# GpSimd weighs each batch when its own factors are there; masks, stores and a tile's scores stand elsewhere

## The edit

It touches five things, all in the order of the work.

1. `weigh(p)` waits for the factors of batch 0, multiplies, and only then waits for those of batch 1; before, it waited once for both. In pair 1, PARTS is 1 in place of 2: one more sum of halves, and two products fewer in `weighted_inputs`.
2. The eight calls of `mask_turned` and `cheb_weights` leave the place before and after `row_factors(1)` and stand after row blocks 5 and 6. In pair 2 the maxima are cut otherwise: three, not four, ahead of `row_factors`, none between `other_factor` and the five `relation_add`; the last gap has three in place of two.
3. TensorE runs `weighted_inputs`, `turn_factors` and `other_factor` one after another ahead of row block 4.
4. In pair 0, rows 1 to 7 take all 16 products with at_hi first, after a wait for ScalarE's high parts alone, and the 8 with at_lo last, after the wait for VectorE's low parts. `save_at(4)` and `save_at(5)` no longer stand after the first half of pair 1 but, with 6 and 7, behind `weigh(2)`.
5. In the first hop of pair 0, VectorE runs `scores(19)` ahead of the eight `low(0, 0, ib)`, `scores(20)` behind them; before, both stood behind.

```diff
--- before.py
+++ after.py
@@ -368,7 +368,7 @@
         order = [kinds[:u + 1].count(kinds[u]) for u in range(len(kinds))]
 
 
-        PARTS = (1, 2, 2, 2)
+        PARTS = (1, 1, 2, 2)
 
 
         HOP_TILES = {0: (3, 4), 1: (5, 6), 2: (7,), 4: (8, 9), 5: (10, 11), 6: (12, 13), 7: (14, 15)}
@@ -689,9 +689,19 @@
 
             def relation_hop(p, ib, blocks=range(NB)):
 
+                b = bank("row", p, ib) if 0 in blocks else place["row", p, ib] % RING
                 if p == 0:
+                    pe.wait_ge(hi_done, 2 * ib + 2)
+                    for jb in blocks:
+                        for v in (v_hi, v_lo):
+                            nc.tensor.matmul(ring[:, b, 0:S * D], at_hi[:, jb, ib * P:(ib + 1) * P],
+                                             v[:, jb, :, :].rearrange("p s d -> p (s d)"),
+                                             start=(jb == 0 and v is v_hi), stop=False)
                     pe.wait_ge(freed["d"], order[place["at", ib, 1]])
-                b = bank("row", p, ib) if 0 in blocks else place["row", p, ib] % RING
+                    for jb in blocks:
+                        nc.tensor.matmul(ring[:, b, 0:S * D], at_lo[:, jb, ib * P:(ib + 1) * P],
+                                         v_hi[:, jb, :, :].rearrange("p s d -> p (s d)"), start=False, stop=False)
+                    return
                 for jb in blocks:
                     for n, (a, v) in enumerate(((at_hi, v_hi), (at_hi, v_lo), (at_lo, v_hi))):
                         nc.tensor.matmul(ring[:, b, 0:S * D], a[:, jb, ib * P:(ib + 1) * P],
@@ -916,11 +926,10 @@
                 first_hop(p)
                 for ib in range(1, 4):
                     relation_hop(p, ib)
+                weighted_inputs(p)
                 turn_factors(p)
-                relation_hop(p, 4, range(3))
-                weighted_inputs(p)
                 other_factor(p)
-                relation_hop(p, 4, range(3, NB - 1))
+                relation_hop(p, 4, range(NB - 1))
                 for ib in range(4):
                     rank_one(p, ib)
                 relation_hop(p, 4, range(NB - 1, NB))
@@ -1611,17 +1620,14 @@
             for p in range(1, PAIRS):
                 value_low(p)
                 if p == 1:
-                    for jb in range(NB - 1):
-                        mask_turned(jb)
                     row_factors(p)
                     other_factor(p)
-                    mask_turned(NB - 1)
                 elif p == PAIRS - 2:
-                    maximum(0, 3, 7)
+                    maximum(0, 3, 6)
                     row_factors(p)
+                    maximum(0, 6, 7)
+                    other_factor(p)
                     maximum(0, 7, NB)
-                    other_factor(p)
-                    maximum(1, 0, 1)
                 else:
                     maximum(S, 0, 5)
                     row_factors(p)
@@ -1634,15 +1640,20 @@
                     relation_stats(p, ib)
                 relation(p, 5)
                 if p == 1:
-                    cheb_weights()
+                    for jb in range(5):
+                        mask_turned(jb)
                 elif p == PAIRS - 2:
-                    maximum(1, 1, 4)
+                    maximum(1, 0, 3)
                 else:
                     maximum(S, 7, NB)
                     maximum(S + 1, 0, 2)
                 relation(p, 6)
+                if p == 1:
+                    for jb in range(5, NB):
+                        mask_turned(jb)
+                    cheb_weights()
                 if p == PAIRS - 2:
-                    maximum(1, 4, 6)
+                    maximum(1, 3, 5)
                 if p == PAIRS - 1:
                     maximum(S + 1, 2, 3)
                     block_low(0)
@@ -1650,7 +1661,7 @@
                 if p == 1:
                     maximum(0, 0, 3)
                 elif p == PAIRS - 2:
-                    maximum(1, 6, NB)
+                    maximum(1, 5, NB)
                 else:
                     maximum(S + 1, 3, 4)
             scores(0)
@@ -1681,10 +1692,12 @@
             for p in range(PAIRS):
                 more = p + 1 < PAIRS
                 base = S * NB * (p + 1)
+                if p == 0:
+                    scores(base + HOP_TILES[0][0])
                 for ib in range(NB):
                     low(p, 0, ib)
                 if more:
-                    for t in HOP_TILES[0]:
+                    for t in HOP_TILES[0][p == 0:]:
                         scores(base + t)
                 else:
                     x_low(0)
@@ -1826,9 +1839,9 @@
                                    square_out(u, k).bitcast(F32)).then_inc(sq_saved[u % 2], 16)
 
             def weigh(p):
-                pool.wait_ge(freed["d"], order[place["v", p, S - 1, 2]])
                 part = weighted(p)
                 for s in range(S):
+                    pool.wait_ge(freed["d"], order[place["v", p, s, 2]])
                     last = tt(part[:, s, :, :], pair_of(p)[:, :, s, :], s_j[:, :, s, :].to_broadcast([P, NB, D]), ALU.mult)
                 n = NB
                 while n > PARTS[p]:
@@ -1862,8 +1875,11 @@
                     roots0(p, half)
                     if half == 1 and p + 1 < PAIRS:
                         weigh(p + 1)
-                    if p < 2:
-                        for jb in range(4 * p + 2 * half, 4 * p + 2 * half + 2):
+                    if p == 0:
+                        save_at(2 * half)
+                        save_at(2 * half + 1)
+                    if p == 1 and half == 1:
+                        for jb in range(4, NB):
                             save_at(jb)
                 if p == PAIRS - 2:
```

## The program it belongs to

```python
x = _layernorm(x + _L0_gnn_ref(x, adj, g_w, g_b, weight, bias))       # relation layer
x = _layernorm(x + _L1_gnn_ref(x, adj, w, a_src, a_dst))              # attention, masked by adj > 0
x = _layernorm(x + _L2_gnn_ref(x, adj, adj, Theta1, bias))            # Chebyshev hops with adj
x = _layernorm(x + _L3_gnn_ref(x, adj, adj, weight_1))                # powers of adj

def _L0_gnn_ref(inputs, relation, g_w, g_b, weight, bias):
    sj = inputs @ w_j
    si = inputs @ w_i
    res = si[:, :, None] + sj[:, None, :] + relation[None] * w_r + g_b
    agg = jnp.einsum('bij,bjd->bid', res, inputs)
    return agg @ weight + bias
```

## Where the time went without the edit

| what | value |
|---|---|
| median of 3 runs | 858.44 us (857.66 to 859.82) |
| the profiled execution, its own time | 858.02 us |
| its span, first to last instruction | 856.2 us |
| PE busy | 837.0 us (98%), 5987 products |
| PEld busy | 777.5 us (91%) |
| DVE busy | 556.2 us (65%) |
| ACT busy | 293.4 us (34%) |
| POOL busy | 193.9 us (23%) |
| granted clock of TensorE | 0.999 of full speed |

### Profiler output for the unedited kernel

How to read it: one execution, slowest core, us unless ns; L and a number is a source line. 1 busy time by engine, 2 the same in 40 slices (tenths; PEclk the granted TensorE clock), 3 DMA queues, 4 the chain that set the end, 5 groups by cost and what they waited for, 6 DMA issues and landing times.

```text
span 856.2 us, 14801 instructions
## 1 busy us (share of the span) xinstructions
PE 837.0 (98%) x5987; PEld 777.5 (91%) x5987; DVE 556.2 (65%) x1394; ACT 293.4 (34%) x633; POOL 193.9 (23%) x246
## 2 busy tenths in 40 slices
PE   8999999999999999999999999999999999999996
PEld 8898889889888889999999999999988888888885
DVE  4574788999999976787678767642434244335555
ACT  6162626463251442325442544332132133210000
POOL 4255436251232520231023102210110000002222
PEclk9999999999999999999999999999999999999999
DMA  7534133265657793200210000000930000590123
GB/s 266 138 115 172 76 124 125 75 221 183 241 198 267 247 303 119 75 2 1 75 52 24 1 1 2 22 2 4 291 100 1 0 2 0 130 255 10 36 64 98
DMA packets 80563, 88.08 MB, mean 103 GB/s; under 512 B 3728, under 2 KB 68304, under 8 KB 79472
## 3 DMA queue, kind: packets, MB, share of 16 engines
q1 hardware_dynamic: 70144, 53.32, 21.0%
q0 software_dynamic: 9632, 33.69, 11.1%
q10 hardware_dynamic: 720, 0.13, 0.1%
HBM read 54.53 MB, written 32.60 MB: 102 GB/s over the span
## 4 chain that ended last, share of the span: by engine, by line
PE 68%; DVE 19%; ACT 5%; POOL 4%; DMA 2%; issue 2%; POOLq 0%; DVEq 0%; SPq 0%; ACTq 0%
PE ring L799 16%; PE ring L823 10%; PE ring L860 10%; PE att L748 9%; PE ring L697 6%; DVE r_plain L1440 4%; DVE r_plain L1443 4%; PE ring L768 4%; PE ring L762 3%; DVE unwanted_plain L1421 3%; POOL r_plain L1832 2%; POOL r_plain L1837 2%; PE ring L835 2%; PE ring L846 2%; PE ring L724 2%
## 5 line engine op out<-in xcount | busy, mean ns | idle before, releaser
L799 PE MATMUL ring<-r,at_hi 128*128 128x256 f32 x1024 | 191.4, 287 | 0.0
L799 PEld LDWEIGHTS ring<-r,at_hi 128*128 128x128 f32 x1024 | 158.4, 191 | 0.0
L799 PE MATMUL ring<-r,at_lo 128*128 128x256 f32 x512 | 144.5, 282 | 0.0
L748 PE MATMUL att<-h_ext_plain,r_plain 128*128 128x129 f32 x1024 | 122.5, 276 | 3.2 <-ACT r_plain L1117 2.9
L748 PEld LDWEIGHTS att<-h_ext_plain,r_plain 128*128 128x128 f32 x1024 | 118.3, 192 | 5.1 <-ACT r_plain L1117 4.7
L1117 ACT ACTIVATE r_plain<-r_plain,e_d 128x1024 f32<-128x1024 f32 x64 | 73.4, 1151 | 104.3 <-DVE r_plain L1443 104.3
L799 PEld LDWEIGHTS ring<-r,at_lo 128*128 128x128 f32 x512 | 97.5, 190 | 0.0
L1753 POOL TENSOR_TENSOR neg_m<-mv,minus_t 128x8 f32<-128x8 f32 x24 | 13.6, 566 | 340.2 <-DVE mv L1470 172.1
L1421 DVE CUSTOM_DVE_ANT_0 unwanted_plain<-r_plain 128x1024 bf16<-128x1024 bf16 x64 | 89.5, 1398 | 1.2
L697 PE MATMUL ring<-r,at_hi 128*128 128x256 f32 x448 | 83.6, 287 | 0.7 <-DVE at_lo L1368 0.7
L823 PE MATMUL ring<-at_hi,r 128*128 128x512 f32 x256 | 82.2, 395 | 0.4
(11 more groups left out here) (172 smaller groups left out, 1468.7 us busy)
## 6 DMA issues: line engine op xcount, KB each, us to landing
r_plain<-shift_row SPq DMA_DIRECT2D x8, 1024.0 KB, 4.9
plain_kept<-r POOLq DMA_DIRECT2D x16, 512.0 KB, 4.9
square_kept<-r POOLq DMA_DIRECT2D x32, 256.0 KB, 4.2
r_plain<-in_adj_dram SPq DMA_DIRECT2D x8, 512.0 KB, 9.2
transposed_kept<-at_hi POOLq DMA_DIRECT2D x8, 512.0 KB, 4.4
transposed_kept<-at_lo POOLq DMA_DIRECT2D x8, 512.0 KB, 5.1
r_plain<-dst_row SPq DMA_DIRECT2D x8, 512.0 KB, 3.9
r_plain<-in_adj_dram POOLq DMA_DIRECT2D x8, 512.0 KB, 5.7
```

The lines of the kernel that those rows point to most:

```text
L748: last = nc.tensor.matmul(att[:, k0, k * (D + 1):(k + 1) * (D + 1)], pt(g)[:, (b0 + k) * P:(b0 + k + 1) * P], h_ext[:, b % S, jb, :], star ...
L799: nc.tensor.matmul(ring[:, b, 0:S * D], a[:, jb, ib * P:(ib + 1) * P], z(hop, lo)[:, jb, :], start=(jb == 0 and n == 0), stop=False)
```

## On the chip

Change in run time: -0.97%.

The change made the kernel faster: 850.13 us (median, 848.94 to 852.00) against 858.6 for the kernel before beside it, ratio 0.9903 with a 95% interval from 0.9879 to 0.9926. Measured a second time it had 849.19 us and 0.9884 (0.9869 to 0.9899). The forecast was 850.2, and faster.

The account below looks back on a forecast made before the run. TensorE, busy 837.0 of 856.2 us, bounds the kernel, so only its short waits can be won. Six terms sum to 7.65 us, about 8 with small waits: 858.4 - 8.0 = 850.4, stated as 850.2, range 847.4 to 853.6.

Parts of the forecast that it names:

- Pair 0: Pair 0: GpSimd's earlier products end weighted_inputs' wait, the hi-first order hides row block 4's low parts; 1.1 us won.
- Pair 1: Pair 1: masks moved away free GpSimd, two products fewer, no left-factor wait; 1.55 us won, between 1.3 and 1.9.
- the column: Between pairs 1 and 2: with stores moved behind weigh(2) the spread column comes earlier, shrinking TensorE's low-part wait; 1.9 us.
- Pairs 2 and 3: Pairs 2 and 3: no wait for GpSimd, a bank freed earlier, no left-factor wait; 0.8 and 0.4 us won.
- the left factor: Pairs 1 to 3: other_factor's weight loads no longer wait for VectorE's left factor; 0.2 us each, between 0 and 0.48.
- the wait for a bank: Pair 2: TensorE's 0.42 us wait for a bank relation_add frees, costing 0.58, goes with the maximum ahead of the additions.
- The stricter reading: Pairs 2 and 3: a product and a sum each still wait for a maximum; TensorE waits some 0.5 us there.
- The hop: First Chebyshev hop: scores of tile 19 fit VectorE's idle time, so waits for tiles 19 and 20 vanish; 1.9 us.
- signs of being wrong: Steps are wrong if, among others, new waits of TensorE for VectorE show between 200 and 300 us.
- VectorE follows: Rival, 150 to 300 us: VectorE does not follow, only 3.1 of 5.75 us won ahead arrive; 853.4; chance 0.13.
- The slower rival: Pairs 0 to 3: batch 0's product and batch 1's low parts block each other; 865 us; chance 0.03.
- the third sum: Pair 1: GpSimd's one more sum of halves costs at most 1.5 us.

Follow-up runs that it names:

- e1: Changed kernel with GpSimd weighing both batches behind one wait again and two blocks left to TensorE from pair 1 on; 852.77 us, ratio 0.9929.
- e7: Changed kernel with pair 0's row blocks 1 to 7 back in the mixed high and low order, behind one wait for VectorE's low parts; 849.93 us, ratio 0.9896.
- b1: Kernel before with one part alone: stores of row blocks 4 to 7 of the transposed matrix behind weigh(2); 856.78 us, ratio 0.9977.
- e6: Changed kernel with the eight masks back beside pair 1's products and cheb_weights behind row block 5; 849.22 us, ratio 0.9889.
- e5: Changed kernel with the factors' transposes and nine products of row block 4 ahead of weighted_inputs again in pairs 1 to 3; 851.28 us, ratio 0.9910.
- e3: Changed kernel with the scores of tile 19 behind the eight low parts of the first Chebyshev hop again; 850.66 us, ratio 0.9900.
- e9: Kernel of e4 with the scores of tile 19 behind the eight low parts of the first hop; 848.65 us, ratio 0.9890.
- e4: Changed kernel with the second block of adj's columns loaded behind the last two squares' stores and the first product with w; 848.37 us, ratio 0.9882.
- a_again: The changed kernel measured once more, unaltered, on one chip beside a repeat of e4; 849.19 us, ratio 0.9884.
- e2: Changed kernel with the stores of row blocks 4 and 5 of the transposed matrix ahead of weigh(2) again; 854.51 us, ratio 0.9948.
- b2: Kernel before with one part alone: the scores of tile 19 ahead of the eight low parts; 857.30 us, ratio 0.9976.

## Afterwards

### Why the prediction came out right

The sum was 8.0 us; the second profile of after has 8.4, the first 6.0, and the median lies 8.5 below. That the number is so near is in part luck, as the terms show:

- **Pair 0**, 1.1: 1.34. e1 and e7 split it into 0.55 for GpSimd and 0.81 for the high-first order; the forecast had 0.4 and 0.7. Shown.
- **Pair 1 and the column**, 1.55 + 1.9 = 3.45: 42.56 - 38.43 = 4.13. The column is 2.35 by b1, which leaves 1.8 for pair 1. The cause given, that moving the masks away frees GpSimd, is right but not needed: the early start of the product does the same without it (e6), and moving them does it without the early start (e1).
- **Pairs 2 and 3**, 0.8 + 0.4: 1.26 and 0.77. Under-sized. Much of it is the order of TensorE around the factors: e5 lost 0.97 and 0.33, where 0.2 each was taken for the left factor. The 0.97 has the wait for a bank in it, which the forecast listed at 0.58 but put down to a maximum that had in fact stayed (e5). The stricter reading of which passes block each other was right for GpSimd and wrong for TensorE: in pair 2 the products took 4.75 us and the sums 5.50, where 3.77 and 3.75 were seen in rows with no maxima beside them, but GpSimd was done 1.3 us before TensorE came. Without the start by batch, 0.78 and 3.0 us would be lost there (e1), for products that run beside maxima and for the clock.
- **The hop**, 1.9. The stretch won 2.36 in the second profile and lost 1.15 in the first. Tiles 19 and 20 ran back to back in both, as forecast. The step that fell short is the reading of the waits ahead of them as one of order alone. The second row of VectorE there in the kernel before, which the prediction did not use, shows what held the scores:

```profile
306.25 1.42 DVE L1488 TENSOR_TENSOR r<-ring,r 128x256 fp32r<-128x256 f32 x4 [1.93 <-DMA square_kept<-r]
```

  The low parts wait twice, for the stores of squares 14 and 15, and the second landed 3.4 us behind the first. In b1, whose scores stand behind as in the kernel before, it was so again, and TensorE waited again:

```profile
303.87 1.42 DVE L1488 TENSOR_TENSOR r<-ring,r 128x256 fp32r<-128x256 f32 x4 [1.75 <-DMA square_kept<-r]
...
308.97 2.05 PE L748 MATMUL att<-h_ext_plain,r_plain 128*128 128x129 f32 x16 [1.02 <-ACT r_plain L1117]
...
311.43 2.05 PE L748 MATMUL att<-h_ext_plain,r_plain 128*128 128x129 f32 x16 [0.40 <-ACT r_plain L1117]
```

  In the second profile of after the second store held the last four low parts as long, and the tiles did not wait:

```profile
299.69 1.42 DVE L1497 TENSOR_TENSOR r<-ring,r 128x256 fp32r<-128x256 f32 x4 [1.61 <-DMA square_kept<-r]
...
303.76 3.74 PE L758 MATMUL att<-h_ext_plain,r_plain 128*128 128x129 f32 x32
```

  So the scores ahead protect tiles 19 and 20 from a late second landing, and are worth 0.4 us where it is not late (e3, e9). Nothing protects the low parts from the first landing (e3), and loads issued ahead of it delay it (e4). In the first profile TensorE was 7.2 us earlier and the stores were issued 7.2 us earlier, but they landed 5.5 and 8.1 us earlier. The prediction had no term for that, and the wait of 1.99 us for VectorE ahead of 300 us is one of its own signs of being wrong.
- **VectorE follows**: from the first square to tile 16 TensorE took 125.15 us against 124.91. In a_again it took 126.27: a column's spread landed 1.14 us late for VectorE, and TensorE waited 1.09 us for the low part of a block of adj. Such waits for VectorE (1.09, 0.72, 0.45 us in a_again, e5 and e2) are the rival's mechanism, at a seventh to a third of its 3.2 us.
- **The slower rival** is refuted: the low parts of batch 1 beside a product took 0.61 us each (0.47 the narrower ones), as did those of batch 0 without one, and the third sum cost 0.8 us where 1.5 was the bound.

Two errors hid each other: upstream won 7.5 us where 5.75 was listed, and the hop of the first profile lost what it should have won. Whether the wait of 1.99 us occurs in a given run hangs on the store of square 14, which took 8.0 and 6.1 us in the two profiles of the same code; why it did, and why the same load took 13.6 us in the first profile of after and 6.4 in the second is open.

### What to carry over

Where two engines hold each other up, it counts which of them begins first: let the one on the path start a moment early, and the filler beside it does most of the waiting (e6). Read for each wait which transfer landed last, and look at what was issued ahead of it: 1 MB of loads moved from ahead of a store that someone waits for brought its landing 5.4 us forward here, and an engine that came 7.2 us earlier got one landing only 5.5 us earlier. And compare kernels by the time between named starts rather than by the whole: equal stretches of 33 to 43 us repeated within 0.05 to 0.2 us here, while the runs of one kernel, of about 850 us, lay 0.6 to 4 us apart.

### What was unexpected of the hardware

- The granted clock of TensorE fell to its lower level behind waits that look harmless, and then stood there for 3.4 us in each of four cases (1.7 us lost). It fell behind waits of 1.49 (e1), 1.99 (after), 2.00 and 2.15 us (e2), and did not behind 1.45 (e3), 1.57 and 0.16 (before) and 1.75 us (b2). So it is no matter of the length alone, and a wait of about 2 us can cost twice its bracket.
- The same 512 KB load (the second at L554) took 8.0 us in the kernel before, 13.6 in the first profile of after and 6.4 in the second, of the same code, while the first, issued 0.6 us ahead of it, took 5.2, 5.3 and 5.0. The 4 KB column took 1.24 or 4.3 to 4.9 us.
- VectorE's masks took 0.61 us each, even beside GpSimd, where they had begun first, and 1.47 beside GpSimd's products and sums that had begun ahead of them (e6).
